# The third one-hot of every group built by VectorE, no longer by GpSimd

### Which function is being tuned?

```python
# layer 0: softmax attention, 16 heads of 8, then layer norm
x = layernorm(x + softmax(q k^T / sqrt(8)) v @ Wo.T + bo) * gamma + beta
# layer 1: every token sees the context rows idx-1, idx, idx+1
q = split(rmsnorm(x, gamma_q) @ Wq.T)
k = split(rmsnorm(ctx, gamma_kv) @ Wk.T)
v = split(rmsnorm(ctx, gamma_kv) @ Wv.T)
mask = abs(arange(K)[None, None, :] - idx[:, :, None]) <= 1
w = where(mask, square(relu(q k^T / sqrt(8))), 0)
x = x + (w / maximum(w.sum(-1), 1e-6)) v @ Wo.T
```

### What does the change do?

GpSimd's instruction for one-hot 2 is taken out of all eight groups. VectorE builds it right behind one-hot 1, in slot 7 of the loop and at two places behind the loop. The semaphore that told of it is kept, and VectorE now raises it.

```diff
                     pool.tensor_tensor(tg[:, :, :], x1[g % 2][:, :, :], x1[g % 2][:, :, :], ALU.mult).then_inc(sqx_ok, 1)
-                    third_onehot(g)
...
-            def third_onehot(g):
-                pool.wait_ge(idx_in[g % 2], 16 * (g // 2 + 1))
-                need(pool, selv_ps, GROUP * (g - 1))
-                pool.tensor_scalar(onehot[g % 2][:, 2, :], idxb[g % 2][:, :], pos[:, 2:3], None, ALU.is_equal).then_inc(oh2_ok, 1)
...
             residual_input(M)
-            third_onehot(M)
...
             scales(L)
-            third_onehot(L)
...
                     onehots(G - 1, 0)
                     onehots(G - 1, 1)
+                    onehots(G - 1, 2)
...
                 last = nc.vector.tensor_scalar(onehot[g % 2][:, j, :], idxb[g % 2][:, :], pos[:, j:j + 1], None, ALU.is_equal)
-                if j == 1:
-                    last.then_inc(oh_ok, 1)
+                if j:
+                    last.then_inc((oh_ok, oh2_ok)[j - 1], 1)
...
             onehots(M, 1)
+            onehots(M, 2)
...
             onehots(L, 1)
+            onehots(L, 2)
```

### What did one profiled run look like?

The page is one execution under the profiler, slowest core; times in us unless marked ns, Lnnn a source line. Parts: engine busy times, 40 slices in busy tenths (PEclk is TensorE's granted clock), DMA queues, the critical chain, the costliest instruction groups (busy, mean ns, idle before and its releaser), DMA issues.

```text
span 268.0 us, 8153 instructions
## 1 busy us (share of the span) xinstructions
PE 209.3 (78%) x3170; PEld 164.4 (61%) x3170; DVE 195.7 (73%) x329; ACT 178.7 (67%) x376; POOL 191.3 (71%) x265
## 2 busy tenths in 40 slices
PE   3525549958958996999699969996889677999673
PEld 1105333836835895779577957795678556888562
DVE  6915675546665898788978897889678844866982
ACT  2223625896897799669966996699658852777501
POOL 8994114904959693999399939994895399779772
PEclk9875755899997999999999999999999997999997
DMA  6498723635534363236323642362020200301002
GB/s 135 168 227 217 173 73 99 175 97 152 166 85 137 103 181 87 80 99 198 106 83 100 188 121 78 103 166 76 2 65 4 61 2 4 101 1 42 4 0 80
DMA packets 33020, 27.05 MB, mean 101 GB/s; under 512 B 3174, under 2 KB 30678, under 8 KB 32982
## 3 DMA queue, kind: packets, MB, share of 16 engines
q1 hardware_dynamic: 31110, 24.96, 33.4%
q10 hardware_dynamic: 1872, 1.58, 2.8%
HBM read 11.51 MB, written 2.12 MB: 51 GB/s over the span
## 4 chain that ended last, share of the span: by engine, by line
POOL 30%; PE 23%; issue 16%; DVE 15%; ACT 7%; DMA 4%; SPq 3%; POOLq 0%; DVEq 0%; ACTq 0%
DVE negm L1234 6%; POOL kv L524 3%; POOL o L571 3%; DVE prod L1272 2%; POOL kvf L520 2%; PE ps_prep L707 2%; PE ps_l L803 2%; PE ps_tok L750 2%; PE ps_b L643 2%; POOL xb L531 2%; POOL x L584 2%; POOL tg L581 2%; DMA keepb<-keep_scr 2%; POOL onehot L589 2%; PE ps_prep L768 2%
## 5 line engine op out<-in xcount | busy, mean ns | idle before, releaser
L1234 DVE TENSOR_REDUCE negm<-ps_a 128x8 f32<-128x1024 f32 x60 | 73.2, 1220 | 27.1 <-PE ps_a L663 27.1
L1057 ACT ACTIVATE probs<-ps_b 128x1024 f32<-128x1024 f32 x64 | 65.3, 1020 | 20.2 <-PE ps_b L643 19.9
L643 PE MATMUL ps_b<-qst,kst 64*128 64x128 bf16 x512 | 26.3, 224 | 4.3 <-ACT probs L1057 2.4
L803 PE MATMUL ps_l<-kv,onehot 128*128 128x128 bf16 x288 | 22.0, 223 | 8.7 <-DVE prod L1272 3.6
L663 PE MATMUL ps_a<-kst,qst 62*128 62x128 bf16 x480 | 24.9, 225 | 2.6 <-DVE negm L1234 2.6
L803 PEld LDWEIGHTS ps_l<-kv,onehot 128*128 128x128 bf16 x288 | 18.2, 100 | 11.3 <-DVE prod L1272 5.2
L643 PEld LDWEIGHTS ps_b<-qst,kst 64*128 64x128 bf16 x512 | 15.0, 96 | 14.2 <-issue 7.3
L663 PEld LDWEIGHTS ps_a<-kst,qst 62*128 62x128 bf16 x480 | 16.8, 99 | 4.3 <-DVE negm L1234 2.6
L689 PE MATMUL ps_prep<-xT,wqk 128*128 128x512 f32 x16 | 12.4, 865 | 8.8 <-DMA wqk<-in_w_qk_dram 4.7
L571 POOL TENSOR_TENSOR o<-prod 128x256 f32<-128x256 f32 x14 | 10.3, 735 | 12.3 <-DVE prod L1272 12.3
L520 POOL TENSOR_TENSOR kvf<-kvf,kv 128x512 f32<-128x512 f32 x16 | 18.5, 1161 | 0.0
(11 more groups left out here) (184 smaller groups left out, 591.2 us busy)
## 6 DMA issues: line engine op xcount, KB each, us to landing
qst<-q SPq DMA_DIRECT2D x48, 128.0 KB, 2.4
kst<-k SPq DMA_DIRECT2D x36, 128.0 KB
xT<-in_xT_dram SPq DMA_DIRECT2D x8, 256.0 KB, 3.3
cT<-in_ctxT_dram SPq DMA_DIRECT2D x8, 256.0 KB, 2.8
cg<-in_ctx_dram SPq DMA_DIRECT2D x8, 256.0 KB, 4.2
xres<-in_x_dram SPq DMA_DIRECT2D x8, 256.0 KB, 4.2
out_dram<-outg SPq DMA_DIRECT2D x7, 256.0 KB, 2.6
kst<-k ACTq DMA_DIRECT2D x12, 128.0 KB
```

The lines of the kernel that those rows point to most:

```text
L643: last = nc.tensor.matmul(ps_b[:, 512 * e + (t % 4) * P:512 * e + (t % 4 + 1) * P], kst[p][rows, t, at:at + S], qst[p][rows, t, at:at + S] ...
L803: last = nc.tensor.matmul(bank[:, P * j:P * (j + 1)], onehot[g % 2][:, j, S * i:S * (i + 1)], kv1[:, b % (4 * GROUP), t, P * which:P * (wh ...
L1057: act.activation(probs[b % 3][:, 1024 * c:1024 * (c + 1)], ps_b[:, :], ACT.Exp, scale=SCALE).then_inc(exp_ok, 1)
L1234: nc.vector.tensor_reduce(negm[j % 2][:, b % 2, :, 4 * c:4 * c + 4], max_bank(i)[:, :].rearrange("p (e t k) -> p e t k", e=2, t=4), AX.X, ...
```

### How fast was the old version?

| | |
|---|---|
| median of three runs | 269.63 us (268.7 to 269.75) |
| profiled execution | 269.79 us |
| its span | 268.0 us |
| TensorE matmul busy | 209.3 us, 78% |
| VectorE busy | 195.7 us, 73% |
| GpSimd busy | 191.3 us, 71% |
| ScalarE busy | 178.7 us, 67% |
| granted TensorE clock, mean | 0.923 |

### What did the forecast say?

It saw no full engine, but a ring of short waits between TensorE, ScalarE and VectorE, with slack in GpSimd. Savings of 0 to 1.2 us, most likely about 0.8, gave 268.8 us, 8 times in 10 between 266.6 and 270.4 us.

### Did it help?

Run time went down by 1.1%.

The changed kernel took 265.54 us (median of 6, 264.87 to 267.53), against 268.88 us for the kernel before on the same chips. The ratio is 0.9888, with a 95% interval of 0.9845 to 0.993: faster by about 3.0 us. In a later session it was 265.11 us against 268.79 us, ratio 0.9874 (0.9844 to 0.9904). The ratio and its interval are estimated from the single executions, so the ratio is not exactly the quotient of the medians (0.9876 in the first comparison).

What follows compares the result with a forecast made beforehand.

Steps and rivals of the forecast that it cites:

- second likeliest outcome: Whole kernel: faster by over 0.5%, chance 0.38; a change within 0.5% had 0.49, slower by over 0.5% had 0.13.
- the 0.8 us that it expected: Whole kernel: most likely saving, about 0.8 us, out of a sum of 0 to 1.2 us saved.
- GpSimd's slack in a loop turn: Each loop turn: 1.58 us taken from GpSimd lengthens its wait for VectorE's variances from 1.14 to about 2.7 us.
- Up to 0.2 us a turn through ScalarE: Loop: ScalarE's 0.20 us wait for GpSimd's residual buffer may reach TensorE; at most 1.2 us over six turns.
- VectorE takes up the extra one-hot: Loop and end part: the extra 0.3 to 0.6 us vanishes in VectorE's waits of 0.88 and 2.51 us.
- The threat that it named as the strongest: Loop: third one-hot delays the score maximum; scores and exponentials turn 0.3 us slower in each of eight groups, giving 272.0 us.
- Nothing behind it moves: Loop turn: nothing behind GpSimd's wait for VectorE's variances moves, as that wait grows to about 2.7 us.
- the end was judged by VectorE's idle time alone: End part: VectorE idles 2.51 us behind the last group's one-hots, so it takes up the extra one-hot there.

### Why the prediction missed

The prediction was 268.8 us with a range down to 266.6 us, and the time was 265.54 us. Of the 4.1 us between 269.63 us, from which it started, and 265.54 us, 0.75 us is the kernel before itself, which took 268.88 us in six executions; the gain is the other 3 us. The prediction gave the right side as its second likeliest outcome, but it got there by luck: the 0.8 us that it expected was to come through ScalarE, which gave nothing, and the place that carried the gain is not in it.

- **GpSimd's slack in a loop turn: right, but not its size.** It said that the 1.58 us taken from GpSimd would turn into a longer wait for VectorE's variances, of about 2.7 us. In the turn looked at, that wait grew from 1.14 to 2.20 us only, as a new wait of 0.71 us for ScalarE's keys took a part. The turn stayed at 26.97 us (26.96 us after).
- **Up to 0.2 us a turn through ScalarE: did not come.** ScalarE's wait of 0.20 us for GpSimd to free a buffer did vanish, but nothing of it reached the turn's length. Six turns gave nothing, not 1.2 us.
- **VectorE takes up the extra one-hot: right, but for a small rest.** It said that the third one-hot would cost 0.3 to 0.6 us and vanish in VectorE's waits. Three took 1.45 us where two had taken 1.17 us. The score maximum behind it came about 0.3 us late, and the wait for GpSimd's squares shrank from 0.88 to 0.64 us. The threat that it named as the strongest, a loop that turns slower by 0.3 us for each group, came at about 0.04 us: four turns took 107.18 us instead of 107.03 us.
- **"Nothing behind it moves": the step that failed.** The prediction followed GpSimd's own work behind the one-hot, and put the wait of the one-hot's reader, TensorE, at nothing without looking at it. This was read off one steady turn and carried over to all eight groups, and the end was judged by VectorE's idle time alone. In a steady turn it holds: TensorE began the picking 1.29 us after the one-hot was done. In the loop's last turn there is no new group to prepare, so TensorE reaches the picking of the sixth group's keys earlier; it was free 0.23 us before GpSimd even began the squares in front of the one-hot. It stood idle for 2.94 us until GpSimd had done the squares (1.04 us) and the third one-hot (1.58 us).

The main cause of the measured gain is this one wait. Moving the sixth group's one-hot alone to VectorE brought 265.89 us against 268.74 us (ratio 0.9915); putting it alone back on GpSimd in the changed kernel brought the time back to 268.26 us (ratio 0.9997); and leaving all eight on GpSimd but building this one two slots earlier gave 266.08 us (ratio 0.992). The other seven one-hots made no difference that the times can tell: with only them on VectorE the kernel took 0.3% less to 0.3% more than before (ratio 0.9966 to 1.0028).

The gain has two parts. The wait itself costs 1.62 us in the traces: 10.15 us with it against 8.53 us without it, from TensorE's matmuls with the seventh group's values to layer 1's next output projection, both at full clock. That is less than 2.94 us, mostly because after the wait is gone TensorE soon waits 1.20 us for VectorE. The second part is TensorE's clock. In the profiled execution before, the clock was granted at 0.50 behind the idle stretch, which cost 1.54 us more, and the last projection ran at half clock too, 1.19 instead of 0.71 us. This part comes and goes: another execution with the same wait of 2.94 us kept its clock at 1.00. With the wait filled by useless matmuls, and so kept in length, the kernel was 0.9 us faster than before on average (ratio 0.9965, 0.9932 to 0.9998). How often the clock falls behind the wait was not counted, and the changed kernel was still 2.1 us faster than the one with the filled wait, not 1.6 us. So the split of the average gain of about 3 us stays rough: 1.6 us for the wait, about 0.9 us for the clock behind it, and a rest that is not shown.

The wait could have been found beforehand. TensorE's timeline of before showed it as idle time released by "issue", that is by nothing that the profile could name. TensorE has three semaphores to wait for at that point (one-hots 0 and 1, one-hot 2, the key-value terms). The Trainium skill ("Perfetto Trace Analysis", Identifying Dependency Chains) says that an instruction waiting on several engines may have extra instructions in front that hold some of its wait conditions; a row that shows 2.94 us of idle time and no releaser is in line with that. The profile's list of who waited for the one-hot named nobody, and still GpSimd's one-hot ended at 222.92 us and TensorE's matmul began at 223.02 us.

### What carries over to other kernels?

Look at where a moved instruction's reader starts, in every copy of it: in the fill, in the steady turns and above all in the last turn of the loop, where the reader's engine has less to do and arrives early. Here the idle time that the profile put down to "issue", in front of an instruction that waits for several semaphores, was a wait all the same; match the end times of the producers to its end. And where a producer is late only once, try moving that one earlier on its own engine: here this brought 2.2 us by the ratio, against 3.0 us for moving all eight to another engine, with intervals that overlap.

### What did the runs show of the hardware?

- An idle stretch of the same length may or may not bring TensorE's clock down. With 2.94 us of idle time the granted clock fell to 0.50 in one execution and stayed at 1.00 in another, and that made 1.54 us of difference.
- The same kernel's executions also differ from the start. Two executions of the changed kernel began the first picking by one-hots at 89.26 and at 91.43 us, with a granted clock of 1.00 and of 0.77 between 75 and 90 us. So the spread of the times, 266.67 to 269.67 us for the kernel before in one session and 264.71 to 267.53 us for the changed kernel in two, is not to be put down to the clock behind the wait alone.
- The same one-hot takes 1.58 us on GpSimd and 0.34 us on VectorE, with GpSimd idle for the first half of it (236.84 us before) and also beside GpSimd's own one-hot (222.00 us). While GpSimd was adding large fp32 tensors, two in a row took VectorE 1.17 us, and three 1.45 us, more than 0.34 us each, so one of them was held up: the longest single one of the kernel before was 0.905 us. The Trainium skill ("GPSIMD Engine Reference", Specifications) says that GpSimd's SBUF interfaces are shared with VectorE in its two-port modes; the 0.905 us agrees with that, the 0.34 us beside GpSimd's one-hot shows no such cost, and no run here took GpSimd's work away to tell the two apart.
